# Two layer normalisations in a row made in one pass, each with its own root of the first variance

### What does this kernel compute?

```python
x = _layernorm(h, axis=-1)
...
def _L2_ffn_ref(x, gamma, beta, Wd, spline_bases, spline_slopes, Wu, scale):
    EPS = 1e-05
    mu = x.mean(-1, keepdims=True)
    var = ((x - mu) ** 2).mean(-1, keepdims=True)
    xn = (x - mu) * jax.lax.rsqrt(var + EPS) * gamma + beta
    xf = xn.reshape(N, D)
    ...  # choose one of 64 tiles for each token, apply its spline network to xf
    return x + y.reshape(B, S, D)
h = h + _L2_ffn_ref(x, ...)
```

### Which lines change?

The stage `ln6b` goes. `ln6` takes a second destination, `twice`. From the one variance v in PSUM, ACT makes a second root, of (1 + eps) v + eps squared, which is what normalising the normalised value again amounts to, and DVE multiplies the same centred values with it into `xfT`. PE and ACT wait for the second product and the second Ln where they waited for the first. A constant `eps_squared` (128 x 1) is added to the resident ones, loaded with them at the start.

```diff
@@ -132,7 +132,7 @@
 LN_EXP_SET = "natural_log_exp_and_others"
 
 
-def norm_stage(nc, chip, name, src, dst, gamma=None, beta=None, add_to=None, centre=None, average=None):
+def norm_stage(nc, chip, name, src, dst, gamma=None, beta=None, add_to=None, centre=None, average=None, twice=None):
 
     with ExitStack() as ctx:
         sb, sem = open_stage(nc, ctx, name)
@@ -147,6 +147,10 @@
         rooted = sem("rooted")
         scaled = sem("scaled")
         shifted = sem("shifted")
+        rstd2 = sb("rstd2", [P, 2, W]) if twice is not None else None
+        logged_twice = sem("logged_twice")
+        rooted_twice = sem("rooted_twice")
+        scaled_twice = sem("scaled_twice")
         block = ctx.enter_context(nc.Block())
         cen, var = chip.pairs[0:3], chip.pairs[3]
         minus_mean = chip.centre if centre is None else centre
@@ -156,7 +160,7 @@
         def _(pe):
             def subtract_mean(n):
                 if n >= 3:
-                    pe.wait_ge(scaled, n - 2)
+                    pe.wait_ge(scaled if twice is None else scaled_twice, n - 2)
                 for k in range(2):
                     mm = nc.tensor.matmul(cen[n % 3][:, k, :], minus_mean[:, :],
                                           src[:, n * W + k * CH:n * W + (k + 1) * CH])
@@ -165,7 +169,7 @@
             def take_mean(n):
                 pe.wait_ge(squared, n + 1)
                 if n >= 1:
-                    pe.wait_ge(logged, n)
+                    pe.wait_ge(logged if twice is None else logged_twice, n)
                 for k in range(2):
                     mm = nc.tensor.matmul(var[:, k, :], mean_of[:, :], sq[:, n % 2, k * CH:(k + 1) * CH])
                 mm.then_inc(averaged, 1)
@@ -198,8 +202,17 @@
                     act.wait_ge(scaled, n - 1)
                 nc.scalar.activation(rstd[:, n % 2, :].rearrange("p (k c) -> p k c", k=2), var, ACT.Ln,
                                      bias=chip.eps[:, 0:1]).then_inc(logged, 1)
+                if twice is not None:
+                    if n >= 2:
+                        act.wait_ge(scaled_twice, n - 1)
+                    nc.scalar.activation(rstd2[:, n % 2, :].rearrange("p (k c) -> p k c", k=2), var, ACT.Ln,
+                                         bias=chip.eps_squared[:, 0:1], scale=1.0 + EPS).then_inc(logged_twice, 1)
                 act.wait_ge(logged, n + 1)
                 nc.scalar.activation(rstd[:, n % 2, :], rstd[:, n % 2, :], ACT.Exp, scale=-0.5).then_inc(rooted, 1)
+                if twice is not None:
+                    act.wait_ge(logged_twice, n + 1)
+                    nc.scalar.activation(rstd2[:, n % 2, :], rstd2[:, n % 2, :], ACT.Exp,
+                                         scale=-0.5).then_inc(rooted_twice, 1)
             act.preload_act_table(ACT.Exp)
 
         @block.vector
@@ -211,6 +224,11 @@
                 root = rstd[:, n % 2, :].rearrange("p (k c) -> p k c", k=2)
                 if add_to is None:
                     nc.vector.tensor_tensor(part, cen[n % 3], root, ALU.mult).then_inc(scaled, 1)
+                    if twice is not None:
+                        dve.wait_ge(rooted_twice, n + 1)
+                        nc.vector.tensor_tensor(twice[:, cols].rearrange("p (k c) -> p k c", k=2), cen[n % 3],
+                                                rstd2[:, n % 2, :].rearrange("p (k c) -> p k c", k=2),
+                                                ALU.mult).then_inc(scaled_twice, 1)
                 else:
                     nc.vector.scalar_tensor_tensor(out=part, in0=cen[n % 3], scalar=gamma, in1=root, op0=ALU.mult,
                                                    op1=ALU.mult).then_inc(scaled, 1)
@@ -2705,11 +2723,10 @@
         chip.sorted_y = chip.scratch_y
         chip.token_row = ctx.enter_context(nc.sbuf_tensor("token_row", [P, NTILE], U32))
         chip.table_row = ctx.enter_context(nc.sbuf_tensor("table_row", [P, P], U32))
-        norm_stage(nc, chip, "ln6", h, xn)
         with ExitStack() as front:
             chip.xfT = front.enter_context(nc.sbuf_tensor("xfT", [P, NB, TP], F32))
             chip.xf_flat = chip.xfT[:, :, :].rearrange("p b t -> p (b t)")
-            norm_stage(nc, chip, "ln6b", xn, chip.xf_flat)
+            norm_stage(nc, chip, "ln6", h, xn, twice=chip.xf_flat)
             with ExitStack() as signs:
                 chip.in_sigs = signs.enter_context(nc.sbuf_tensor("in_sigs", [P, NTOK], BF16))
                 chip.sigs = signs.enter_context(nc.sbuf_tensor("sigs", [P, SIGS], BF16))
@@ -2905,6 +2922,7 @@
     d["tok_b"] = a["L0_tok_b"].reshape(P, 1)
     d["ident"] = np.eye(P, dtype=np.float32)
     d["eps"] = np.full((P, 1), EPS, np.float32)
+    d["eps_squared"] = np.full((P, 1), EPS * EPS, np.float32)
     d["average"] = np.full((P, P), 1.0 / P, np.float32)
     d["centre"] = (np.eye(P) - 1.0 / P).astype(np.float32)
     d["shut"] = np.where(np.arange(2 * P + T)[None, :] == 2 * P + np.arange(P)[:, None], np.float32(-3e38),
@@ -3024,6 +3042,7 @@
         chip.average = resident("average", [P, P])
         chip.ident = resident("ident", [P, P])
         chip.eps = resident("eps", [P, 1])
+        chip.eps_squared = resident("eps_squared", [P, 1])
         declare_resident(chip, resident)
         chip.all_in = 16 * len(chip.weights)
         h = chip.hT[:, :, :].rearrange("p b t -> p (b t)")
```

### What did one profiled run look like?

One profiled execution on the slowest core, in us unless ns is written; L12 is line 12 of the kernel. 1 busy time (PEld: TensorE's weight loads), 2 busy tenths in 40 slices (PEclk: granted clock), 3 DMA queues, 4 the chain that ended last, 5 costly groups with the idle time before them and its releaser, 6 DMA issues. The chain is left out here.

```text
span 4989.6 us, 78356 instructions
## 1 busy us (share of the span) xinstructions
PE 3977.8 (80%) x22959; PEld 2469.2 (49%) x22959; DVE 2735.4 (55%) x8220; ACT 2227.9 (45%) x5351; POOL 1147.5 (23%) x1640
## 2 busy tenths in 40 slices
PE   7999994888883999579999999983377776586593
PEld 4555551333332555346666666641367676264352
DVE  0566665334432223246666666647499998364363
ACT  2555653333341333144544454441377776243241
POOL 0333330000003312312222222210411112311633
PEclk8999997678776999789999999995699999797796
DMA  3300000222110211110000000001111111100232
GB/s 117 106 0 0 0 0 4 57 46 57 47 20 25 60 43 53 41 51 1 1 1 1 1 1 1 1 11 34 50 48 48 48 48 40 38 2 7 84 88 68
DMA packets 253298, 167.82 MB, mean 34 GB/s; under 512 B 125649, under 2 KB 232578, under 8 KB 252162
## 3 DMA queue, kind: packets, MB, share of 16 engines
q1 hardware_dynamic: 216194, 109.34, 7.8%
q0 software_dynamic: 20736, 48.07, 3.2%
q10 hardware_dynamic: 16128, 7.35, 0.5%
HBM read 108.25 MB, written 71.09 MB: 36 GB/s over the span
## 5 line engine op out<-in xcount | busy, mean ns | idle before, releaser
L2600 ACT ACTIVATE spl_line<-spl_hn,spl_dicept,spl_dslope 128x128 f32<-128x128 f32 x1008 | 399.9, 480 | 90.7 <-ACT spl_y L2588 56.3
L2559 PE MATMUL psum<-spl_table,spl_part 128*128 128x128 f32 x3584 | 440.1, 283 | 0.0
L2559 PEld LDWEIGHTS psum<-spl_table,spl_part 128*128 128x128 f32 x3584 | 430.8, 200 | 0.2 <-issue 0.2
L2655 DVE SCALAR_TENSOR_TENSOR spl_part<-spl_hn,spl_line 128x128 f32<-128x128 f32 x1792 | 370.9, 282 | 0.1
L1778 PE MATMUL psum<-at_both 128*128 128x128 f32 (+2 forms) x1536 | 329.7, 358 | 0.2 <-DVE at_bent L1899 0.2
L1096 DVE TENSOR_REDUCE at_qk<-psum 128x2 f32<-128x742 f32 x192 | 178.5, 931 | 266.6 <-PE psum L958 265.5
L438 POOL TENSOR_SCALAR at_probs<-at_probs,at_inverse 128x371 f32<-128x371 f32 x384 | 219.6, 594 | 393.7 <-DVE at_inverse L594 393.7
L1922 POOL TENSOR_SCALAR at_probs<-at_probs,at_inverse 128x128 f32<-128x128 f32 (+2 forms) x384 | 194.3, 519 | 466.9 <-DVE at_inverse L1886 459.4
L1778 PEld LDWEIGHTS psum<-at_both 128*128 128x128 f32 x1536 | 246.0, 190 | 111.0 <-issue 56.1
L555 ACT ACTIVATE at_probs<-at_probs,at_negmax 128x371 f32<-128x371 f32 x384 | 228.9, 597 | 157.3 <-DVE at_negmax L583 157.3
L1815 ACT ACTIVATE at_both<-psum 128x256 f32<-128x256 f32 (+2 forms) x192 | 114.7, 597 | 402.3 <-DVE at_both L1864 402.3
(11 more groups left out here) (406 smaller groups left out, 8636.0 us busy)
## 6 DMA issues: line engine op xcount, KB each, us to landing
ex_xs<-part_x SPq DMA_DIRECT2D x224, 64.0 KB, 1.9
part_y<-ex_y SPq DMA_DIRECT2D x224, 64.0 KB
flat_qkv<-at_tok SPq DMA_DIRECT2D x48, 256.0 KB, 2.0
at_flat<-flat_qkv SPq DMA_DIRECT2D x96, 100.0 KB, 2.4
part_x<-in_zeros SPq DMA_DIRECT2D x4, 1792.0 KB, 15.8
sorted_x<-in_zeros SPq DMA_DIRECT2D x4, 1792.0 KB, 35.2
spl_xs<-sorted_x SPq DMA_DIRECT2D x112, 64.0 KB, 1.7
sorted_y<-spl_y ACTq DMA_DIRECT2D x112, 64.0 KB, 1.5
```

Source lines behind the costliest of these rows:

```text
L2559: mm = nc.tensor.matmul(Y[k % 2][:, 0:P], part[:, k % 2, g, :], table[:, k, P:2 * P], start=(at == 0), stop=(at == GRID - 1))
L2600: nc.scalar.activation(line[:, k % 2, g, :], hn[:, k % 2, :], ACT.Identity, scale=dslope[:, k % 2, g:g + 1], bias=dicept[:, k % 2, g:g + 1 ...
L2655: nc.vector.scalar_tensor_tensor(out=part[:, j, g, :], in0=hn[:, j, :], scalar=g / GRID, in1=line[:, j, g, :], op0=ALU.is_ge, op1=ALU.mult ...
```

### How fast was the old version?

| what | value |
|---|---|
| median of 3 runs | 4991.09 us (4987.57 to 4994.03) |
| the profiled execution | 4991.38 us, span 4989.6 us |
| PE busy | 3977.8 us (80%) |
| DVE busy | 2735.4 us (55%) |
| ACT busy | 2227.9 us (45%) |
| POOL busy | 1147.5 us (23%) |
| mean granted TensorE clock | 0.887 |

### What happened to the run time?

The kernel needs nearly the same time, 0.37% less.

| | median | runs |
|---|---|---|
| before | 4992.20 us | 6 (4984.84 to 4995.16) |
| after | 4971.31 us | 6 (4966.19 to 4977.79) |

The ratio is 0.9963, 95% interval 0.995 to 0.9975: 18.5 us faster by the ratio (12.5 to 25), 20.9 by the medians. The profiled execution after has a span of 4974.4 us (4989.6 before).

What follows compares the result with a forecast made beforehand. The prediction took the second pass to lie wholly on the path and ACT to pace the merged one: -29.85 for the pass, +11.0 added, +0.5 for the constant, -18.4 us in sum, giving 4972.7 us, range 4965 to 4982.

Steps and rivals of the forecast that it cites:

- A whole pass goes, since nothing runs beside it: Second normalisation pass, alone on the path: its removal, from last product of the first to its own last, saves 29.85 us.
- ACT sets the pace of the merged pass: Merged normalisation pass: one added Ln and Exp per chunk, 2.17 us, make ACT alone the limit, with 5.36 us of work.
- PE's eight matmuls of a chunk: Merged pass: half as many per microsecond of ACT as before, so they should hide and add no time.
- The pace is 5.5 us a chunk: Merged pass: 5.36 us of ACT work and some 0.1 of gaps make about 5.5 us per chunk, over four intervals.
- The last interval is 4.4 us: End of the merged pass: the last interval between products holds no Square, so it takes about 4.4 us.
- From first to last product 26.4 us: Merged pass: 4 x 5.5 + 4.4 = 26.4 us instead of 17.75, so 8.65 us more.
- 1.1 us for the first Exp behind a second Ln: Start of the merged pass: the first Exp stands behind a second Ln, adding 1.1 us.
- 1.2 for the second product at the end: End of the merged pass: the last chunk has a second product, adding 1.2 us.
- The loads of the constant cost at most 0.5 us: Initial loads: one more constant costs 0.5 us at most.
- PE's clock at half through the whole pass, 4981 us: Milder miss, merged pass: PE rests more, clock 0.50, 7.0 us of PE a chunk instead of 5.5; time about 4981 us.
- the clock back later in the spline stage, 5003 us: Strongest slower case: 60 us of spline-stage matmuls at half speed lose 30 us, about 5003 us; chance of slower 0.03.

### Why the prediction held, and which of its terms did not

The main cause of the outcome is the second normalisation pass, which stood alone on the path: 29.85 us in the trace before, of which the merged pass, longer than the single one, gives 10.3 back. With the merge undone and the new constant and semaphores kept, the kernel took 4994.6 us against 4994.5 for the kernel before. With the merge kept but without the second root, the second product a copy in SBUF, and the PSUM pair released after the first product, it took 4964.6 us, 29.8 us less than before.

The prediction was 4972.7 us (4965 to 4982), 18.4 us faster; measured were 4971.3 us, 20.9 us faster by the medians and 18.5 by the ratio. Point by point, with the traces of the two profiled executions:

- **A whole pass goes, since nothing runs beside it.** Forecast 29.85 us, right. Even its size is a matter of the clock: with the merge undone it took 28.6 us, since PE left half clock earlier in its first matmuls (5.33 against 6.54 us, mean granted clock up to the first averaging 0.68 against 0.55).
- **ACT sets the pace of the merged pass.** Right for four of its five intervals. One more ACT instruction a chunk, of no use and in nobody's chain, made the interval between products 5.76 instead of 4.81 us. It was nearer than it looked: with the second root taken out, the interval fell not to the 3.55 us of one pass but to 4.0 on average (20.0 us over five), and only with the pair released after the first product to 3.55. The second product, which holds the PSUM pair 1.1 us longer, is a limit close behind ACT. The sum named no such limit, and needed none.
- **PE's eight matmuls of a chunk (as the trace counts them, the program has four) hide behind ACT.** Right inside the pass, but with little to spare: in a middle chunk the variance was ready 0.37 us before ACT read it. The reason given, half as many matmuls per microsecond of ACT's work, is too kind: that work went from 3.19 to 5.36 us a chunk, so they are 0.6 times as many. In the last chunk they did not hide.
- **The pace is 5.5 us a chunk.** This step failed: it was 4.81. The forecast added the durations of five instructions (5.36 us) and put gaps on top. But ACT's instructions overlap: in a middle chunk of the merged pass starts lie 0.90 to 1.00 us apart where the durations read 1.04 to 1.15. The trace before had it already: an Exp of 1.06 us started at 3350.03 and the Square behind it at 3350.99, not at 3351.09. Over four intervals the term was 2.8 us too large. The Trainium skill, ScalarE: Activation LUTs, section "What ACT_TABLE_LOAD costs", states: "Back-to-back ACTIVATEs overlap by ≈ 93 ns." The trace agrees in the first chunk, where neighbours overlap by 0.10 to 0.12 us; in a middle one it is 0.14 to 0.16.
- **The last interval is 4.4 us.** It was 5.90, so this term was 1.5 us too small, and ACT did not set it. ACT's own four steps are 3.9 us from start to start; then it stood idle 1.89 us for the averaging. PE had paused 2.68 us with no further mean to subtract, and its averaging then took 3.60 us at half clock, 1.2 of 2.4 GHz (granted clock 0.98 in the pause, 0.54 in the averaging). With two spare matmuls in that pause the averaging took 1.88 us at a granted clock of 1.00, and the interval was 4.43. That this is the 4.4 of the forecast is luck: 0.42 us of it is still a wait of ACT for PE. In the single pass before, PE paused 1.30 us at that place and the averaging took 1.96 us at a granted clock of 1.00. The Trainium skill, TensorE: Matmul & The Clock Gate, section "What's actually happening", says that the gate is set by how busy PE has been recently. The traces agree: the averaging took 3.60 us behind the longer pause and 1.88 to 1.96 us behind the shorter ones.
- **From first to last product 26.4 us.** It was 25.15: 4 x 4.81 + 5.90. Added to the 17.75 of one pass 7.40, forecast 8.65. Of the 2.8 us that the pace was too large, the last interval took 1.5 back.
- **1.1 us for the first Exp behind a second Ln and 1.2 for the second product at the end.** Measured 0.85 and 1.12. The first product came another 0.9 us later in this execution, since PE stood at half clock longer at the start of the pass (6.57 against 5.68 us for the first eight matmul records, mean granted clock 0.54 against 0.63 up to the first averaging). This is not of the change: with the merge undone the same eight took 6.66 us in one pass and 5.33 in the other of one execution.
- **The loads of the constant cost at most 0.5 us.** With the merge undone the time was that of before (ratio 1.000, 0.999 to 1.0009). The first table load of the normalisation behind the loads came at 91.12 instead of 90.96 us, 0.16 us later. The forecast gave no row for its bound; in the trace before, the loads of neighbouring small constants are issued 0.47 to 0.56 us apart, which fits it.
- **PE's clock at half through the whole pass, 4981 us**, and **the clock back later in the spline stage, 5003 us**: neither happened. The mean clock of the pass was 0.83, that of the 103.4 us behind it 0.52 (0.50 before), and all that lies behind the pass together took 0.6 us less.

Measured sum: 29.85 - 7.40 - 0.85 - 0.9 - 1.12 = 19.58 us. That is 1.2 us from the 18.4 forecast, partly by luck: the pace was priced 2.8 us too dear, the last interval 1.5 too cheap, and the 0.9 us of clock at the start was in no term. What the range had to hold is larger than any of these terms: the start of the pass moved by up to 18.7 us (3331.4 to 3350.1) between profiled executions of kernels that, but for the load of the new constant, do the same work up to it.

### What carries over to other kernels?

A stage that runs alone is worth its whole length, start and drain included, and the stage that takes over its work gives back only what lengthens its own slowest engine, plus one instruction at either end. To price that, take the distance from start to start of neighbouring instructions on that engine, not their durations, and look for a second limit close behind, here the PSUM buffer that a second reader holds longer. Where an engine that used to set the pace now waits, ask whether its clock will still be up when its result is next waited for.

### What did the runs show of the hardware?

- ACT's instructions of 1024 columns, when none has to wait, start 0.90 to 1.01 us apart in the merged pass: 0.90 us behind a Square, 0.95 behind an Exp and 1.00 behind a Ln. An Exp that reads the result of the Ln right ahead starts 1.14 us behind it. Two Ln and then their two Exp take 0.3 us less per chunk than Ln, Exp, Ln, Exp.
- The durations that the profile shows for ACT grow while the distance does not. In the merged pass the second Ln reads 1.11 us in the first chunk and, in the fifth:

```profile
3371.52 1.20 ACT L208 ACTIVATE ln_rstd<-psum,w_eps_squared 128x1024 f32<-128x1024 f32 x1
3372.52 1.15 ACT L211 ACTIVATE ln_rstd<-ln_rstd 128x1024 f32<-128x1024 f32 x1
```

  Still 1.00 us from start to start, as in every chunk; in the last one, after a wait, the duration is back to 1.11. Why a duration grows was not looked into.
- Behind PE pauses of 1.1 to 1.7 us inside these passes the next two matmuls of 512 columns took 1.88 to 1.98 us, at a granted clock of 1.00 where it was read. Behind pauses of 2.68, 3.39 and 3.80 us they took 3.60, 3.60 and 3.43 us, at 0.54, 0.53 and 0.57. During these pauses the granted clock still read 0.98, 1.00 and 0.94.
